# Order of the first loads in an eight-core attention and feed-forward kernel: value weights behind two x tiles, bias table and later q and k weights behind ten, feed-forward weight blocks from the ninth x tile on

## The edit

The eight loads of `wv_bf` are issued by GpSimd behind the statistics of the second x tile and no longer at its program's start. The loads of `j_bf`, of the bias table and of the second pair's q and k weights are issued behind those of the tenth tile. SyncE issues the first feed-forward block behind the ninth x tile (before: behind the fifth), so that it issues 8 blocks between the x tiles where it issued 12. U_EARLY is 6 for 10. VectorE waits for the constants at its third tile for the first.

```diff
-U_EARLY = 10
+U_EARLY = 6
...
             for t in range(4, NT):
                 E.wait_ge(v_xn, t - 3)
                 E.dma_start(out=x_sb[:, t % 4, :], in_=x_in[t * 128:(t + 1) * 128, :]).then_inc(l_x[t % 4], 16)
-                load_block(t - 4)
+                if t >= 8:
+                    load_block(t - 8)
...
-            for u in range(NT - 4, NU):
+            for u in range(NT - 8, NU):
                 load_block(u)
...
             load_qk(0)
-            for kc in range(8):
-                E.dma_start(out=wv_bf[:, kc, :], in_=wvT[kc * 128:(kc + 1) * 128, :]).then_inc(l_wv, 16)
-            E.dma_start(out=j_bf[:], in_=j_in).then_inc(l_j, 16)
-            E.dma_start(out=rpb_dram, in_=rpbmt).then_inc(l_rpb, 16)
-            load_qk(1)
...
                 E.tensor_tensor(nbx[:, t:t + 1], nbx[:, t:t + 1], rsx[:, t:t + 1], OP.mult).then_inc(p_rsx, 1)
+                if t == 1:
+                    for kc in range(8):
+                        E.dma_start(out=wv_bf[:, kc, :], in_=wvT[kc * 128:(kc + 1) * 128, :]).then_inc(l_wv, 16)
+                if t == 9:
+                    E.dma_start(out=j_bf[:], in_=j_in).then_inc(l_j, 16)
+                    E.dma_start(out=rpb_dram, in_=rpbmt).then_inc(l_rpb, 16)
+                    load_qk(1)
...
                 norm_x(t)
-                if t == 0:
+                if t == 2:
                     E.wait_ge(l_const, 32)
```

## The program it belongs to

```python
def layer(x, ...):                                # x: (8, 2048, 1024) f32
    x = x + layernorm(attn(layernorm(x)))
    return x + layernorm(ffn(layernorm(x)))

def attn(x):                                      # 16 heads of 64
    q, k, v = split(x @ W_w.T + W_b)              # W_w: 3072 x 1024
    a = q @ k.T / sqrt(1024); a = where(causal, -inf, a)
    a = a + rpb[j - i + 2047]                     # relative bias, one table per head
    y = x + (softmax(a) @ v) @ proj_w.T + proj_b
    return layernorm(y) * ln_g + ln_b

def ffn(x):                                       # w_gate, w_up: 4096 x 1024; w_down: 1024 x 4096
    def bitlinear(x, w):
        s = 1 / mean(abs(w)); wq = clip(round(w * s), -1, 1) / s   # mean over the whole matrix
        t = 127 / max(abs(x), axis=-1)
        return (clip(round(x * t), -128, 127) / t) @ wq.T
    return bitlinear(silu(bitlinear(x, w_gate)) * bitlinear(x, w_up), w_down)
```

## Where the time went without the edit

| | |
|---|---|
| time, median of 3 runs | 1458.52 us (1453.63 to 1458.85) |
| the profiled execution's own time | 1447.3 us |
| its span on the slowest core | 1445.7 us (cores 1415.7 to 1445.7) |
| PE busy | 1241.0 us (86%) |
| DVE busy | 816.6 us (56%) |
| ACT busy | 588.1 us (41%) |
| chain that ended last | PE 40%, DMA 28%, DVE 16%, issue 7%, ACT 6% |
| in it: loads of `chunk` (wuT, wgT, wdT) | 8% + 8% + 7% |

### One profiled run, no edit

How to read it: one execution, slowest core, us unless ns; L and a number is a source line. 1 busy time by engine, 2 the same in 40 slices (tenths; PEclk the granted TensorE clock), 3 DMA queues, 4 the chain that set the end, 5 groups by cost and what they waited for, 6 DMA issues and landing times.

```text
span 1445.7 us, 24022 instructions; the slowest of 8 cores (1415.7 to 1445.7 us)
## 1 busy us (share of the span) xinstructions
PE 1241.0 (86%) x8064; PEld 499.7 (35%) x8064; DVE 816.6 (56%) x1137; ACT 588.1 (41%) x738; POOL 244.1 (17%) x385
## 2 busy tenths in 40 slices
PE   1889989998999998005799999999999999999984
PEld 0443323232233322002344444444444444444431
DVE  3674635354666688813566556665566556665531
ACT  1224868787688788001312332133222332133220
POOL 4230011010111211001102220222112220222002
PEclk9999999999999999557899999999999999999997
DMA  9659998898777888770155546555655647455554
GB/s 207 178 176 203 245 211 259 175 263 156 196 197 207 220 252 259 249 232 23 37 134 136 139 124 178 126 134 146 146 153 132 139 131 175 131 125 148 130 146 116
DMA packets 203687, 243.34 MB, mean 168 GB/s; under 512 B 92960, under 2 KB 167200, under 8 KB 203568
## 3 DMA queue, kind: packets, MB, share of 16 engines
q1 hardware_dynamic: 198624, 228.90, 60.0%
q0 software_dynamic: 4944, 12.90, 5.3%
HBM read 212.58 MB, written 16.91 MB: 159 GB/s over the span
## 4 chain that ended last, share of the span: by engine, by line
PE 40%; DMA 28%; DVE 16%; issue 7%; ACT 6%; POOL 1%; SPq 1%; DVEq 1%; POOLq 0%; ACTq 0%
PE ps_g L608 12%; PE ps_u L611 11%; PE ps_dn L623 11%; DMA chunk<-wuT 8%; DMA chunk<-wgT 8%; DMA chunk<-wdT 7%; DVE stage L713 3%; ACT gu_i L971 3%; DVE wacc L686 3%; PE ps_pj L596 2%; PE ps_v L506 2%; DMA x_sb<-x 2%; DVE wg_sb L713 1%; ACT g_act L965 1%; DMA b_bc<-lnb_row 1%
## 5 line engine op out<-in xcount | busy, mean ns | idle before, releaser
L928 ACT ACTIVATE p_sb<-ps_s 128x1024 bf16<-128x1024 f32 (+1 forms) x320 | 280.0, 900 | 62.6 <-PE ps_s L556 50.7
L608 PE MATMUL ps_g<-wg_sb,xq_fm 128*128 128x512 fp8e4 x1024 | 245.3, 383 | 32.2 <-DMA xq_fm<-xq_tm 30.4
L623 PE MATMUL ps_dn<-wd_sb,gq_fm 128*128 128x512 fp8e4 x1024 | 238.0, 381 | 15.1 <-ACT ob L977 12.4
L611 PE MATMUL ps_u<-wu_sb,xq_fm 128*128 128x512 fp8e4 x1024 | 243.7, 381 | 0.0
L808 DVE TENSOR_TENSOR gu<-g_act,ps_u 128x512 f32<-128x512 bf16 x128 | 87.5, 684 | 242.6 <-ACT g_act L965 242.6
L965 ACT ACTIVATE g_act<-ps_g,rsg 128x512 bf16<-128x512 f32 x128 | 87.0, 681 | 315.2 <-PE ps_u L611 315.2
L686 DVE TENSOR_REDUCE wacc<-chunk 128x1 f32<-128x1024 f32 x96 | 116.4, 1218 | 99.7 <-DMA chunk<-wdT 45.1
L608 PEld LDWEIGHTS ps_g<-wg_sb,xq_fm 128*128 128x128 bf16 x1024 | 100.5, 98 | 156.2 <-issue 38.7
L623 PEld LDWEIGHTS ps_dn<-wd_sb,gq_fm 128*128 128x128 bf16 x1024 | 100.3, 98 | 138.2 <-issue 19.6
L611 PEld LDWEIGHTS ps_u<-wu_sb,xq_fm 128*128 128x128 bf16 x1024 | 100.8, 98 | 122.7 <-issue 3.4
L551 PE MATMUL ps_s<-oT,k_sb 64*64 64x512 bf16 (+3 forms) x1280 | 122.9, 371 | 13.7 <-issue 8.1
(11 more groups left out here) (88 smaller groups left out, 1107.7 us busy)
## 6 DMA issues: line engine op xcount, KB each, us to landing
wd_sb<-wd_q SPq DMA_DIRECT2D x128, 512.0 KB, 3.9
chunk<-wgT SPq DMA_DIRECT2D x64, 512.0 KB, 5.9
chunk<-wuT SPq DMA_DIRECT2D x64, 512.0 KB, 6.0
chunk<-wdT SPq DMA_DIRECT2D x64, 512.0 KB, 5.3
x_sb<-x SPq DMA_DIRECT2D x16, 512.0 KB, 5.9
xr<-x SPq DMA_DIRECT2D x16, 512.0 KB, 4.6
out<-ob SPq DMA_DIRECT2D x16, 512.0 KB, 3.0
w<-rpb_bf POOLq DMA_DIRECT2D x16, 264.0 KB, 7.5
```

The costliest lines, as they stand in the source:

```text
L608: E.matmul(ps_g[k % 2][:], xq_fm[:, t % 2, kc, :], wg_sb[:, kc, k * 512:(k + 1) * 512], start=(kc == 0), stop=(kc == 7))
L611: mm = E.matmul(ps_u[k % 2][:], xq_fm[:, t % 2, kc, :], wu_sb[:, kc, k * 512:(k + 1) * 512], start=(kc == 0), stop=(kc == 7))
L623: mm = E.matmul(ps_dn[:, fh * 512:(fh + 1) * 512], gq_fm[:, kc, :], wd_sb[:, pi % 4, kc - 4 * i, fh * 512:(fh + 1) * 512], start=(kc == 0) ...
L928: E.activation(p_sb[:, gg % 3, :, 0:n], ps_s[gg % 2][:, :, 0:n], AF.Exp, scale=1.0).then_inc(a_exp, 1)
```

## Forecast, written ahead of the run

TensorE's wait for x was taken to bound the first stage, then the weight units, with attention having slack. A gain of 12.5 us and a price of 9.5 us made -3 us: 1455.5 us, range 1446 to 1465.

## On the chip

The edit cost 0.78% of the run time.

The changed kernel is slower: the ratio of its time to that of the kernel before is 1.0078 (95% interval 1.0039 to 1.0116). Medians are 1464.74 us against 1452.62 us, of 13 runs each; the medians are over all runs, and the ratio leaves out the slow ones, in which one half of the chip ran at a lower clock. 0.78% of 1452.6 is 11.3 us. On the 1458.5 us that were known at the prediction this is 1469.9 us, outside the range of 1446 to 1465. The profiled execution took 1464.74 us, with spans of 1441.3 to 1462.4 us on the cores.

A forecast was written before the change was run, and what follows sets the result against it.

The forecast's parts named there:

- the gain that did not come: First stage: it ends 10 to 14 us earlier as x tiles no longer share the DMA; entered as -12.5 us.
- the price: Behind the first stage: four more summed units at 2.37 us each, so 9.5 us.
- the x tiles would come forward: First stage: without value weights and blocks on the DMA, first q and k groups run by about 27 us, before 38.7.
- the landing of the value weights: First stage: issued near 13 us with less beside them, they land at 33 to 38 us; the first values wait for them.
- The pace from the first values on: First stage: 65.5 of 80 us are TensorE work, the other 14 transposes and x waits, of which 3 are given back.
- The strongest way to a slower end: First stage: weights land only at 45 us, TensorE gains nothing, four units remain, 1468 us; slower by over 0.5% had 0.17.

## Looking back

### Why the prediction of 1455.5 us, a gain of 3 us, was wrong

The main cause of the measured +0.78% (11.3 us): the value weights, now issued at 12 to 16 us behind the x tiles, land at 44.0 us (39.0 before; medians of the cores) and hold TensorE, so the first stage ends where it ended before, 122.7 us against 123.6, while four more weight sums stand behind it, and the last sum starts 14.5 us later. Two runs show it. With the value weights put back to the program's start and everything else as changed, the last values come at 118.0 us and the ratio to the kernel before falls from 1.0078 to 1.0012 (0.9969 to 1.0054). With their issue left late but x tiles seven and on held until they have landed, they land at 34.2 us, the last values come at 116.1 us and the ratio is 0.9999 (0.9954 to 1.0045). Each of the two intervals touches that of the changed kernel (1.0039 to 1.0116) at its end. The differences, 0.66% and 0.79%, have about 0.6% either way if the errors are independent (an estimate), and both runs point the same way.

The forecast added a first stage that ends 12.5 us earlier to sums that take 9.5 us longer. Measured were 0.9 us earlier and 15.2 us longer. So 11.6 us of the miss are the gain that did not come, and 5.7 us are the price.

Point by point:

- That the x tiles would come forward and the first q and k groups run by about 27 us was right: they start at 27.7 us (38.7 before). Most of it came from the value weights: with these issued first and all else as changed, the groups start at 34.3 us, against 28.6 in the changed kernel and 38.1 before (medians of the cores). What brought x forward is what made the weights late.
- The step that failed is the landing of the value weights, put at 33 to 38 us "with less beside them". From their last issue they took 29.8 us, nearly the 32.6 of before, where the forecast landing allowed 17 to 22. Less was beside them in name only: between 10 and 40 us SyncE issued nine transfers of 512 KB before and eight in the changed kernel. Between 30 and 36 us of the changed kernel the two queues held these shares of the 16 engines (packets, MB, share):

```profile
q1 hardware_dynamic: 258, 0.93, 53.1%
q0 software_dynamic: 260, 0.48, 49.7%
```

  q0 is the queue of the value weights, q1 that of the x tiles and blocks: with work in both they got the same number of packets, and the kernel before shows the same in this stretch (246 and 246). Between 26 and 28 us of the changed kernel, where q1 was between two loads, q0 got 158 packets and q1 28. So a load that is issued 9 us later and gets half the engines ends last. By the Trainium skill, page "DMA: Bandwidth & Descriptors", section "Queues, rings and completion order", each DMA engine takes turns between the queue rows that have work, packet by packet; the trace agrees, with 258 packets against 260 in these 6 us. The four blocks taken out of the first 40 us were replaced by x tiles that came forward, up to the tenth, and two blocks. TensorE can use none of them from the sixth tile on before the values of the first tile are made, because its program has them in that order. A count of what is issued ahead of the landing would have shown it.
- The pace from the first values on, 80 us less 3 us given back, was nearly right: 78.4 us, 80.5 before. In it TensorE lost 3.1 us on the first tile of values, which took 6.53 us for 3.45: it had stood idle for 12.65 us, and the granted clock from 45 to 65 us was 0.83 of full speed (1.00 in this stretch before), so part of it ran at 1.2 GHz and not 2.4. That is the slowest core; the others of the changed kernel had 0.83 to 0.95. The two stretches, before and after (us, busy us of PE, PEld, DVE, ACT and POOL, granted clock, DMA share, GB/s):

```profile
45.00:65.00 20.00, 17.30 (x103) 8.43 (x102) 14.99 (x20) 4.44 (x5) 5.02 (x12) 1.00 0.53 171
```
```profile
45.00:65.00 20.00, 19.18 (x98) 8.80 (x99) 10.90 (x16) 3.19 (x4) 4.74 (x11) 0.83 0.32 106
```

  The forecast had no term for what a longer wait costs behind it.
- The price of four more sums, 9.5 us, was too small for these four. It took the mean of 2.37 us a unit. 86, 90 and 94 sums took 203.8, 219.0 and 228.0 us: the first four more cost 15.2 us (11.5 to 13.2 in the three other kernels with 90 sums), the next four 9.0, and all eight 3.0 us each. Why the first four cost more than the next is not shown. That four blocks are in their buffers when the stage begins flatters the mean, but explains a part only: 203.8 us over the other 82 blocks are 2.49 us.
- What the prediction did not have: a unit taken out of the first stage shortens that stage too. With the block part alone moved, the last values came 6.5 us earlier; with two early units in place of six, 8.3 us earlier, and the last sum started no later (342.0 us against 342.6). Each part of the forecast must be followed to the start of the last weight sum, not only the one that is moved.
- The strongest way to a slower end was named rightly, and nearly to the number: weights landing at 45 us, TensorE gaining nothing, the price left, 1468 us against 1469.9 measured on the same basis. The way is what happened; that the number is so near is in part luck, since the price in it was 9.5 us and the sums took 15.2. The chance of 0.17 for a slower end was too small for a way whose condition was 7 us behind the late end of the forecast landing, in a stretch where the DMA engines were 96% busy before the change (0 to 44 us).

What stays open: the last unit starts 21.8 us later in the profiled execution of the changed kernel, the time is 11.3 us longer in the mean of the runs. A part of this lies in the two executions: the profiled one of the kernel before took 1447.3 us, 5.3 us less than the median of its runs, that of the changed kernel 1464.74 us, its median. 14.5 us of the 21.8 stand at the last sum, most of the rest in the ternary phase. That phase took 277.7 to 278.8 us in the three kernels that have six early units together with the late bias table and late second q and k weights, and 272.0 to 273.8 us in the other four. Two of these three took no measurably longer than the kernel before (1.0012 and 0.9999), and there is one profiled execution of each, so it is not shown that these 5 us belong to the change or that they cost time. That the late bias table and second q and k weights cost nothing by themselves is shown only to within the intervals, about 0.4%.

### What to carry to other kernels

When transfers are moved behind others, list what will be in flight until the moved one lands, from every queue. Here two loaded queues got the same number of packets, and the load that was issued later landed last until the other queue was held back. Loads that nobody can use before it lands should wait for it; holding them here took its landing from 44.0 to 34.2 us at the price of one wait. Price work that moves between stages by what more of it costs where it goes, and not by the mean of what is there (here 9.0 to 15.2 us for four sums, where the mean gave 9.5), and credit it in the stage that it leaves.

### What the runs showed of the hardware

- A pure casting load (f32 to bf16) fills the engines but delivers less: between 24 and 30 us of the kernel in which x tiles seven and on wait for the value weights, q0 (GpSimd's queue) alone took all engines and delivered 0.95 MB in 6 us, 0.16 MB/us as written. In the same stretch of the changed kernel, where 189 of 532 packets were plain loads of x and blocks, 0.62 and 0.71 MB were moved, 0.22 MB/us.
- In the ternary phase of the changed kernel cores 0 and 1, 2 and 3, and so on go together while the pairs differ: 272.4 and 269.2, 283.3 and 284.7, 274.2 and 274.0, 286.4 and 286.3 us. So they do in the kernel with x tiles held (284.0 and 282.6, 282.0 and 283.1, 271.5 and 271.0, 271.3 and 273.4), but not everywhere: in the kernel before, cores 4 and 5 took 275.3 and 282.9 us. By the Trainium skill, page "HBM Reference", section "Specifications (TRN2)", the two cores of a pair share one domain of memory and its bandwidth; that these two kernels go by pairs fits it, but no run here ran one core of a pair alone.
- There are short stretches where the DMA engines show as busy and hardly move anything. On core 1 of the changed kernel, 195 to 205 us (share in tenths, then GB/s in 40 slices):

```profile
DMA  0066600433036797989699999990000099090098
GB/s 0 0 16 2 16 0 0 19 2 16 0 4 35 118 133 84 121 90 90 84 170 104 168 152 100 82 49 16 0 0 0 16 16 16 0 33 0 0 18 18
...
chunk<-wuT SPq DMA_DIRECT2D x1, 512.0 KB, 24.7
```

  A block took 24.7 us to land there, against 6.0 us in the median of this core's blocks. It was not tried what causes them. The kernel before has one too: from 176.3 to 177.5 us of its core 5 the engines show as 90% busy or more at 33 to 66 GB/s.
